# Output stores of a Fourier layer moved from SyncE's queue to ScalarE's, at fixed places among its activations

## The chip, the cores and the metric

The kernel runs on one core of a Trainium2 chip. The metric is the device time of one execution in microseconds (us). Each time is given as the median of several runs; a profiled execution of the same kernel gives the trace from which all rows below come.

## The reference

One layer of a Fourier neural operator on an image batch of 16 x 64 channels x 256 x 256, all float32:

```python
x_ft = jnp.fft.rfft2(x, axes=(-2, -1))
top = jnp.einsum('bixy,ioxy->boxy', x_ft[:, :, :MX, :MY], w1)      # 16 x 16 low modes, complex
bot = jnp.einsum('bixy,ioxy->boxy', x_ft[:, :, H - MX:, :MY], w2)
out_ft = zeros; out_ft[:, :, :MX, :MY] = top; out_ft[:, :, H - MX:, :MY] = bot
x_spec = jnp.fft.irfft2(out_ft, s=(H, W), axes=(-2, -1))
x_loc = jnp.einsum('oi,bixy->boxy', conv_w, x) + conv_b[None, :, None, None]
h = jax.nn.gelu(x_spec + x_loc + x, approximate=False)
# group norm: 32 groups of 2 channels, mean and variance over the whole image
return (h - mu) / jnp.sqrt(var + EPS) * gn_w + gn_b
```

## The kernel before

The program has three stages. The forward stage reads all 16 images once and forms their low modes; the middle stage mixes the modes over channels; the inverse stage, from about 1000 us to the end, reads each image a second time, adds the inverse transform, applies Gelu and group norm, and writes the output. The change touches the inverse stage alone.

**Tiles and the ring.** An image lies in SBUF as 128 partitions, split into TILES = 16 tiles of 128 x 2048 float32, 1 MiB each. Tile t of image b has the running number k = 16b + t. All tiles pass through a ring of RING = 20 slots: tile k sits in slot k mod 20, as input, then as Gelu output, then as normalized output, all in place. Its slot is free again when its store has landed, and the next tile in it is k + 20, that is, tile t + 4 of the next image. The slots carry the names `x_tiles` (4 of them) and `home` (16).

**TensorE (PE).** Per tile it runs two groups of 1024 columns. Each group multiplies the tile by `mix` (L516) and adds the inverse transform along the row (L520, from `row_modes`) into one half of `ps_main`. Ahead of every even tile stands one inverse transform along the column (`kh_inverse`, L488) for the slice of rows after the present one. Before a tile, PE waits until its load has landed (`ring_in`, in `pixels`). In tile 1 of an image stand two small matmuls for the group norm of the image before, `group_mean` (L495) and `group_spread` (L501), with half of tile 1's first group between them.

**ScalarE (ACT).** Per tile two Gelus (L613), one for each group, each waiting for PE's group (`pre`); at every even tile also four casts of `ps_slice` into `row_modes` (L601).

**VectorE (DVE).** Per tile four statistics (L716), one `norm` (L694) of a tile of the image before, and at every even tile four subtractions for `row_modes` (L690). The norm of tile t + 2 of the image before is done in tile t of this image (LEAD = 2); the norms of tiles 0 and 1 stand ahead of tile 0. Between two images stands the chain that turns statistics into scale and shift (L719 to L730), through PE and GpSimd (POOL).

**GpSimd (POOL).** Copies of parts of `row_modes` (L779, L783), a permutation of the modes, and one power per image (L770).

**SyncE (SP).** Its program issues all DMAs of the inverse stage, in this order per image: the four fetches of modes (L357), then for t = 0 to 15 the store of tile t (wait for its `norm`, L369, then issue, L370) and the load into the slot of tile t - 1 (wait for that store's landing, L329, then issue, L330). The order is written out by hand; each wait holds what is behind it on SP.

Of the kernel before, what the change touches and what calls it, by code (L numbers as in the profile page):

```python
# [25 lines left out]
B, C, H, W = 16, 64, 256, 256  # L26
# [23 lines left out]
TILE = 2048  # L50
# [9 lines left out]
TILES = HH * W // TILE  # L60
# [10 lines left out]
PHASES = 5  # L71
# [70 lines left out]
def fno_layer(nc, x, w1_re, w1_im, w2_re, w2_im, conv_w, conv_b, gn_w, gn_b, const, out):  # L142
    ctx = ExitStack()
    with ctx:
# [6 lines left out]
        def sem(name):  # L151
            return ctx.enter_context(nc.semaphore(name))
# [36 lines left out]
        ring = xs + [home[:, t, :] for t in range(TILES)]  # L189
# [53 lines left out]
        rstd_done = sem("rstd_done")  # L243
        normed = sem("normed")
        sp_turn = sem("sp_turn")
        stored = [sem(f"stored{i}") for i in range(RING)]


        def at_ring(b, t):

            i, j = (0, b) if isinstance(b, int) else b
            b = PHASES * i + j
            return b, (TILES * j + t) % RING, RING // PHASES * i + (TILES * j + t) // RING

        x_a = x.rearrange("b (g t c) (p r) w -> p b g t c (r w)", g=SETS, c=PAIR, r=2)
        x_b = x.rearrange("b c h w -> b (c h w)").rearrange("b (p n) -> p b n", p=P)
        out_b = out.rearrange("b c h w -> b (c h w)").rearrange("b (p n) -> p b n", p=P)
# [14 lines left out]
        def _(sp):  # L272
# [63 lines left out]
            for j in range(STORES):  # L336
# [3 lines left out]
                first = MX_STORE * j if j < STORES // 2 else SLOTS - MX_STORE * (j - STORES // 2 + 1)  # L340
# [21 lines left out]
            fetch_modes(0)  # L362


            def store(b, t):

                b, r, _ = at_ring(b, t)
                sp.wait_ge(normed, TILES * b + t + 1)
                sp.sem_inc(sp_turn, 1)  # L369
                sp.dma_start(out_b[:, bass.ds(b, 1), t * TILE:(t + 1) * TILE]  # L370
                             .rearrange("p a n -> p (a n)"), ring[r]).then_inc(stored[r], 16)

            for t in range(NX, TILES):
                load(0, t)
                if t == 2 * NX:
# [5 lines left out]
            def next_load(b, t):  # L381

                b = (0, b) if isinstance(b, int) else b
                t += RING
                b = (b[0], b[1] + t // TILES)
                if not isinstance(b[0], int) or PHASES * b[0] + b[1] < B:
                    load(b, t % TILES)

            def stores_and_loads(b, more):

                if more:
                    n = at_ring(b, 0)[0]
                    sp.wait_ge(permuted, 2 * JJ * (n + 2))
                    sp.sem_inc(sp_turn, 1)
                    fetch_modes(n + 2)
                for t in range(TILES):
                    store(b, t)
                    if t:
                        next_load(b, t - 1)
                next_load(b, TILES - 1)  # L400

            stores_and_loads(0, True)
            with sp.Fori(0, 2) as i:
                for j in range(1, PHASES + 1):
                    stores_and_loads((i, j), True)
            for j in range(1, PHASES + 1):
                stores_and_loads((2, j), 2 * PHASES + j < B - 2)
            for r, done in enumerate(stored):
                sp.wait_ge(done, 16 * ((B * TILES - r - 1) // RING + 1))

# [143 lines left out]
        def _(act):  # L554
# [45 lines left out]
                    src = ps_slice[32 * q:32 * q + 32, jj, :].rearrange("p (j r s) -> p j r s", j=8, s=2)  # L600
                    nc.scalar.copy(dst, src).then_inc(high, 1)  # L601

            def image(image, last):
                b = at_ring(image, 0)[0]
                for t in range(TILES):
                    r = at_ring(image, t)[1]
                    nxt = t // SL_TILES + 1
                    if t % 2 == 0 and not (last and nxt == SL):
                        high_parts(b + nxt // SL, nxt % SL, t % SL_TILES // 2)
                    for g in (2 * t, 2 * t + 1):  # L610
                        act.wait_ge(pre, GROUPS_B * b + g + 1)
                        o = g % 2 * GRP
                        nc.scalar.activation(ring[r][:, o:o + GRP],  # L613
                                             ps_main[:, 2 * (g % 2):2 * (g % 2) + 2, :].rearrange("p a n -> p (a n)"),
                                             ACT.Gelu, bias=params[:, 0:1]).then_inc(gelu, 1)

            act.wait_ge(setup_done, 5)

# [3 lines left out]
                nc.scalar.copy(modes[:, o, 0:MY], raw[:, 0, o]).then_inc(first_real, 1)  # L622
            for jj in range(JJ):
                high_parts(0, 0, jj)
            image(0, False)
            with act.Fori(0, 2) as i:
                for j in range(1, PHASES + 1):
                    image((i, j), False)
            for j in range(1, PHASES + 1):
                image((2, j), j == PHASES)  # L630


        @block.vector
        def _(dve):
# [38 lines left out]
            for g in range(1, 8 * STORES, 2):  # L673
                j, xx = g // 8, g // 2 % MX_STORE
# [17 lines left out]
            def norm(image, t):  # L692
                _, r, _ = at_ring(image, t)
                nc.vector.tensor_scalar(ring[r], ring[r], scale, shift, ALU.mult, ALU.subtract).then_inc(normed, 1)  # L694

            def before(image):
                return (image[0], image[1] - 1) if isinstance(image, tuple) else image - 1

            def image(image, first, last):

                b = at_ring(image, 0)[0]
                if not first:
                    for t in range(LEAD):
                        norm(before(image), t)
# [123 lines left out]
```

## Time and profile before

| | |
|---|---|
| median of 3 runs | 2569.24 us (2565.42 to 2573.49) |
| profiled execution, its own time | 2570.55 us |
| its span, first to last instruction | 2568.8 us |
| busy PE / DVE / ACT / POOL | 2174.9 / 1733.2 / 1040.3 / 692.0 us |
| bytes moved | 837.14 MB, 326 GB/s over the span |
| stores and loads of the inverse stage | 256 and 256, 1 MiB each |

A busy share is an average over the three stages, so the rows below are taken by stage and by image. A wait row says which engine's instruction waited, for whom, how long in all, how many times, and the longest. A DMA's landing time runs from its issue until its completion is counted; it holds the time it stood behind other transfers.

### The profile page before, as it was taken

How to read it: one execution, taken by the hardware profiler on the slowest of the kernel's cores; microseconds unless marked ns; L12 is line 12 of the kernel's file. 1: busy time of each engine (PE TensorE's matmuls, PEld its weight loads, DVE VectorE, ACT ScalarE, POOL GpSimd, SP SyncE). 2: the span in 40 equal slices, each digit the busy share in tenths (PEclk: the TensorE clock that was granted, in tenths of full speed). 3: DMA queues.
4: the chain of work that ended last, by engine and by line, in shares of the span. 5: the costliest groups of instructions: out<-in, count | busy, mean ns of one | idle time of the engine just before them, and what ended most of it. 6: DMA issues, size and time to landing. Idle time of an engine off the chain costs nothing.

```text
span 2568.8 us, 31773 instructions
## 1 busy us (share of the span) xinstructions
PE 2174.9 (85%) x10308; PEld 1224.9 (48%) x10308; DVE 1733.2 (67%) x2245; ACT 1040.3 (40%) x1254; POOL 692.0 (27%) x336
## 2 busy tenths in 40 slices
PE   6867687686777989898898898988988988988982
PEld 2222232222222986565565565655655655655651
DVE  2423243233433126799899897898898898898895
ACT  0211121111212115555555554655655655655651
POOL 0000000000000004344443453453453453453440
PEclk9989899898999989999999998999999999999996
DMA  9999999999999645399998997999999999999898
GB/s 365 342 323 365 318 330 366 320 355 295 360 364 285 119 151 210 133 369 355 343 376 336 341 359 300 336 373 345 342 374 343 336 376 342 344 376 345 321 371 330
DMA packets 251083, 837.14 MB, mean 326 GB/s; under 512 B 18256, under 2 KB 51920, under 8 KB 185168
## 3 DMA queue, kind: packets, MB, share of 16 engines
q1 hardware_dynamic: 250960, 835.61, 90.3%
q8 instruction: 64, 1.05, 0.2%
q14 instruction: 59, 0.48, 0.1%
HBM read 562.91 MB, written 272.63 MB: 325 GB/s over the span
## 4 chain that ended last, share of the span: by engine, by line
PE 65%; DMA 17%; DVE 7%; issue 3%; SPq 3%; POOL 2%; ACT 1%; DVEq 0%; POOLq 0%; ACTq 0%
PE ps_main L516 31%; DMA x_tiles<-in_x 16%; PE ps_main L520 8%; PE ps_slice L488 8%; PE ps_slice L423 6%; PE ps_main L437 5%; DVE home L694 3%; SPq L280 3%; PE ps_extra L423 2%; PE ps_slice L469 2%; PE ps_main L469 2%; DVE stats L716 2%; POOL row_modes L783 2%; DVE row_modes L690 2%; DMA out<-home 1%
## 5 line engine op out<-in xcount | busy, mean ns | idle before, releaser
L516 PE MATMUL ps_main<-home,mix 128*128 128x512 f32 x1632 | 869.9, 615 | 85.8 <-POOL row_modes L783 85.4
L520 PE MATMUL ps_main<-idft_w,row_modes 128*128 128x256 f32 x2048 | 838.4, 491 | 0.0
L520 PEld LDWEIGHTS ps_main<-idft_w,row_modes 128*128 128x128 f32 x2048 | 396.3, 194 | 512.3 <-issue 512.3
L613 ACT ACTIVATE home<-ps_main,params 128x1024 f32<-128x1024 f32 x408 | 454.8, 1115 | 438.9 <-PE ps_main L520 436.7
L779 POOL CAST row_modes<-row_modes 32x2048 fp32r<-32x2048 f32 x128 | 252.7, 1974 | 1315.4 <-ACT row_modes L601 1294.9
L716 DVE BATCH_NORM_STATS2 stats<-home 128x6 f32<-128x512 f32 x816 | 506.3, 678 | 49.0 <-ACT home L613 48.5
L783 POOL CAST row_modes<-row_modes 32x2048 fp32r<-32x2048 f32 x128 | 341.1, 2665 | 310.5 <-DVE row_modes L690 302.5
L643 DVE STREAM_TRANSPOSE sums<-ps_slice 128x512 f32<-128x512 f32 x128 | 133.0, 1056 | 375.0 <-PE ps_main L437 231.4
L423 PE MATMUL ps_slice<-x_tiles,dft_h 128*64 128x512 f32 x1024 | 256.7, 630 | 136.0 <-DMA x_tiles<-in_x 136.0
L690 DVE TENSOR_TENSOR row_modes<-ps_slice,row_modes 32x512 fp32r<-32x512 f32 x512 | 352.7, 689 | 22.3 <-ACT row_modes L601 5.7
L601 ACT CAST row_modes<-ps_slice 32x512 fp32r<-32x512 f32 x512 | 308.0, 602 | 124.9 <-PE ps_slice L488 115.5
L567 ACT COPY spec<-cols 32x512 f32 x64 | 68.8, 1075 | 672.2 <-DVE cols L654 671.1
L694 DVE TENSOR_SCALAR home<-home,small 128x2048 f32<-128x2048 f32 x204 | 331.6, 1635 | 3.2
L423 PE MATMUL ps_extra<-x_tiles,dft_h 128*64 128x512 f32 x1024 | 244.5, 603 | 67.8 <-DMA x_tiles<-in_x 65.5
L516 PEld LDWEIGHTS ps_main<-home,mix 128*128 128x128 f32 x1632 | 256.0, 194 | 93.7 <-issue 58.2
L488 PE MATMUL ps_slice<-idft_h,modes 64*128 64x64 f32 x2048 | 261.9, 280 | 13.7 <-ACT modes L622 9.7
L488 PEld LDWEIGHTS ps_slice<-idft_h,modes 64*128 64x128 f32 x2048 | 244.2, 192 | 31.0 <-ACT modes L622 9.9
L516 PE MATMUL ps_main<-x_tiles,mix 128*128 128x512 f32 x416 | 225.0, 623 | 27.1 <-POOL row_modes L783 27.1
L643 DVE STREAM_TRANSPOSE sums<-ps_extra 128x512 f32<-128x512 f32 x128 | 133.1, 1056 | 152.1 <-PE ps_extra L423 151.6
L423 PEld LDWEIGHTS ps_slice<-x_tiles,dft_h 128*64 128x64 f32 x1024 | 69.4, 142 | 318.8 <-issue 278.1
L423 PEld LDWEIGHTS ps_extra<-x_tiles,dft_h 128*64 128x64 f32 x1024 | 64.8, 136 | 238.1 <-issue 202.7
L613 ACT ACTIVATE x_tiles<-ps_main,params 128x1024 f32<-128x1024 f32 x104 | 115.9, 1114 | 118.9 <-PE ps_main L520 118.3
(50 smaller groups left out, 1021.3 us busy)
## 6 DMA issues: line engine op xcount, KB each, us to landing
x_tiles<-in_x SPq DMA_DIRECT2D x512, 512.0 KB, 7.5
home<-in_x SPq DMA_DIRECT2D x204, 1024.0 KB, 8.8
out<-home SPq DMA_DIRECT2D x204, 1024.0 KB, 7.7
x_tiles<-in_x SPq DMA_DIRECT2D x52, 1024.0 KB, 8.8
out<-x_tiles SPq DMA_DIRECT2D x52, 1024.0 KB, 7.9
modes<-mixed_modes SPq DMA_DIRECT2D x64, 128.0 KB, 5.3
weights<-in_L_conv_w_re SPq DMA_DIRECT2D x3, 2048.0 KB, 19.5
weights<-in_L_conv_w_im SPq DMA_DIRECT2D x3, 2048.0 KB, 20.6
```

The lines of the kernel that those rows point to most:

```text
L423: mm = pe.matmul(ps_tile[t % TURNS][g * NF:(g + 1) * NF, :], dft_h[:, r, :], x_t[:, g, :, r, :], start=(r == 0), stop=(r == 1))
L488: mm = pe.matmul(ps_slice[:, jj, i * 64:(i + 1) * 64], w, idft_h[0:C, sl * 64:(sl + 1) * 64], start=True, stop=True)
L516: pe.matmul(bank, mix[:], ring[r][:, o:o + BANK], start=True, stop=True, skip_group_check=True)
L520: mm = pe.matmul(bank[:, a * W:(a + 1) * W], rows[sl % 2][:, row, :], idft_w[:], start=False, stop=True, skip_group_check=True)
L601: nc.scalar.copy(dst, src).then_inc(high, 1)
L613: nc.scalar.activation(ring[r][:, o:o + GRP], ps_main[:, 2 * (g % 2):2 * (g % 2) + 2, :].rearrange("p a n -> p (a n)"), ACT.Gelu, bias=par ...
L643: nc.vector.transpose(dst, src).then_inc(a_turned, 1)
L690: nc.vector.tensor_tensor(part[1], src, part[0].bitcast(F32), ALU.subtract).then_inc(low, 1)
L694: nc.vector.tensor_scalar(ring[r], ring[r], scale, shift, ALU.mult, ALU.subtract).then_inc(normed, 1)
L716: nc.vector.bn_stats(stats[:, 2 * g + k, :], ring[r][:, o:o + BANK]).then_inc(bn, 1)
L779: nc.gpsimd.tensor_copy(part[1], part[0].bitcast(F32)).then_inc(copied, 1)
L783: nc.gpsimd.tensor_copy(part[3], part[2].bitcast(F32)).then_inc(copied, 1)
```

## The change

The stores leave SP's program. In ACT's program, after the second Gelu of tile t (t at least 1) of image b stands the store of tile t - 1 of image b - 1, with its wait for `normed`; behind tile 15 stand two stores, of tiles 14 and 15. Image 0 has none, and the 16 stores of the last image stand at ACT's end. SP keeps the fetches of modes and the loads, each still behind the landing of the store that frees its slot.

```diff
-            def store(b, t):
-                b, r, _ = at_ring(b, t)
-                sp.wait_ge(normed, TILES * b + t + 1)
-                sp.sem_inc(sp_turn, 1)
-                sp.dma_start(out_b[:, bass.ds(b, 1), t * TILE:(t + 1) * TILE]
-                             .rearrange("p a n -> p (a n)"), ring[r]).then_inc(stored[r], 16)
...
-            def stores_and_loads(b, more):
+            def loads(b, more):
...
                 for t in range(TILES):
-                    store(b, t)
-                    if t:
-                        next_load(b, t - 1)
-                next_load(b, TILES - 1)
+                    next_load(b, t)
...
+            def store(image, t):
+                b, r, _ = at_ring(image, t)
+                act.wait_ge(normed, TILES * b + t + 1)
+                act.sem_inc(act_turn, 1)
+                act.dma_start(out_b[:, bass.ds(b, 1), t * TILE:(t + 1) * TILE]
+                              .rearrange("p a n -> p (a n)"), ring[r]).then_inc(stored[r], 16)
+
-            def image(image, last):
+            def image(image, first, last):
...
                                              ACT.Gelu, bias=params[:, 0:1]).then_inc(gelu, 1)
+                    if t and not first:
+                        store(before(image), t - 1)
+                if not first:
+                    store(before(image), TILES - 1)
...
+            for t in range(TILES):
+                store((2, PHASES), t)
```

On ACT, in an image of the loop, four Gelus of two tiles stood in a row before. A REGISTER_ALU computes a wait's value, an ISA row is a semaphore instruction with its wait.

```order
L611 REGISTER_ALU
L613 ACTIVATE x_tiles<-ps_main,params 128x1024 [waits pre]
L611 REGISTER_ALU
L613 ACTIVATE x_tiles<-ps_main,params 128x1024 [waits pre]
L611 REGISTER_ALU
L613 ACTIVATE x_tiles<-ps_main,params 128x1024 [waits pre]
L611 REGISTER_ALU
L613 ACTIVATE x_tiles<-ps_main,params 128x1024 [waits pre]
```

The same place of the changed program; Gelu is L614 there.

```order
L612 REGISTER_ALU
L614 ACTIVATE x_tiles<-ps_main,params 128x1024 [waits pre]
L612 REGISTER_ALU
L614 ACTIVATE x_tiles<-ps_main,params 128x1024 [waits pre]
L599 REGISTER_ALU
L601 ISA [waits normed]
L601 DMA out<-x_tiles 128x2048
L612 REGISTER_ALU
L614 ACTIVATE x_tiles<-ps_main,params 128x1024 [waits pre]
L612 REGISTER_ALU
L614 ACTIVATE x_tiles<-ps_main,params 128x1024 [waits pre]
L599 REGISTER_ALU
```

A wait for `normed` and a store now stand behind every second Gelu, and ahead of the next tile's Gelus.

On SP, in an image of the loop, before: the store of a tile stands between the loads of two slots.

```order
L370 ISA [waits normed]
L370 DMA out<-home 128x2048
L330 ISA [waits stored12]
L330 DMA home<-in_x 128x2048
L368 REGISTER_ALU
L370 ISA [waits normed]
L370 DMA out<-home 128x2048
L330 ISA [waits stored13]
L330 DMA home<-in_x 128x2048
```

The same place of the changed program, where a load is L334.

```order
L334 ISA [waits stored12]
L334 DMA home<-in_x 128x2048
L334 ISA [waits stored13]
L334 DMA home<-in_x 128x2048
L334 ISA [waits stored14]
L334 DMA home<-in_x 128x2048
```

The loads keep their order and their waits; nothing stands between them but the fetches of modes, once per image.

## Rows read from the trace of the kernel before

**Rows 1.** First line of the profile's page: span and instructions.

```profile
span 2568.8 us, 31773 instructions
```

**Rows 2.** PE's waits in the inverse stage, 1160 to 2520 us: total, times, longest.

```profile
PE ps_main L516 <- POOL row_modes L783: 101.4, 14, 8.7
...
PE ps_main L516 <- DMA home<-in_x: 0.5, 1, 0.5
```

**Rows 3.** One image by engine (image 3): us, busy of each (instructions), granted clock, DMA share, GB/s.

```profile
1351.90:1448.60 96.70, 89.56 (x390) 56.00 (x388) 88.94 (x119) 54.93 (x66) 44.57 (x21) 0.95 0.92 344
```

**Rows 4.** DVE between images 2 and 3: start, us, instruction, [idle before it <- releaser].

```profile
1351.90 1.89 DVE L719 BATCH_NORM_AGGREGATE small<-stats 128x2 f32<-128x384 f32 x1
1355.94 0.16 DVE L721 TENSOR_TENSOR small<-small,ps_extra 128x1 f32<-128x1 f32 x1 [2.15 <-PE ps_extra L495]
...
1365.64 1.35 DVE L694 TENSOR_SCALAR home<-home,small 128x2048 f32<-128x2048 f32 x1
```

**Rows 5.** PE in image 3: tile 1, then the first matmul of tiles 4 to 9.

```profile
1355.63 0.28 PE L495 MATMUL ps_extra<-small,group 128*128 128x1 f32 x2
1355.77 1.11 PE L516 MATMUL ps_main<-home,mix 128*128 128x512 f32 x2
...
1356.95 0.28 PE L501 MATMUL ps_extra<-small,group 128*128 128x1 f32 x2
...
1380.56 2.07 PE L516 MATMUL ps_main<-home,mix 128*128 128x512 f32 x2 [7.14 <-POOL row_modes L783]
...
1387.01 1.02 PE L516 MATMUL ps_main<-home,mix 128*128 128x512 f32 x2
...
1397.89 1.02 PE L516 MATMUL ps_main<-home,mix 128*128 128x512 f32 x2
...
1404.28 1.12 PE L516 MATMUL ps_main<-home,mix 128*128 128x512 f32 x2
...
1408.77 1.02 PE L516 MATMUL ps_main<-home,mix 128*128 128x512 f32 x2
```

**Rows 6.** ACT in image 3: the second Gelu of tiles 4, 5 and 6.

```profile
1387.21 1.11 ACT L613 ACTIVATE home<-ps_main,params 128x1024 f32<-128x1024 f32 x1 [1.08 <-PE ps_main L520]
...
1391.58 1.11 ACT L613 ACTIVATE home<-ps_main,params 128x1024 f32<-128x1024 f32 x1 [1.07 <-PE ps_main L520]
...
1398.09 1.11 ACT L613 ACTIVATE home<-ps_main,params 128x1024 f32<-128x1024 f32 x1 [0.94 <-PE ps_main L520]
```

**Rows 7.** SP in image 3: stores of tiles 2 and 3 and a load.

```profile
1364.17 0.35 SPq L330 DMA_DIRECT2D home<-in_x  x1
1367.14 0.33 SPq L370 DMA_DIRECT2D out<-home  x1
...
1372.19 0.33 SPq L370 DMA_DIRECT2D out<-home  x1
```

**Rows 8.** ACT's first copy of the program.

```profile
19.66 0.16 ACT L573 COPY params<-ps_main 128x3 f32<-128x3 f32 x1 [17.64 <-PE ps_main L447]
```

**Rows 9.** ACT's sequencer, line L575: ns min/median/max, first and last start.

```profile
L575 ACTq MOVE  x1: 35/35/35, 19.7 to 19.7; - x1
```

**Rows 10.** DMA issues of 1360.0 to 1360.2 us: the store at 1360.06, count, KB, us to landing.

```profile
out<-home SPq DMA_DIRECT2D x1, 1024.0 KB, 3.9
```

**Rows 11.** DMA issues of 952.4 to 952.8 us: a load with no other tile under way.

```profile
home<-in_x SPq DMA_DIRECT2D x1, 1024.0 KB, 4.9
```

**Rows 12.** DMA issues of 1359 to 1392 us, the first tiles of image 3: median landing.

```profile
out<-home SPq DMA_DIRECT2D x7, 1024.0 KB, 4.8
home<-in_x SPq DMA_DIRECT2D x6, 1024.0 KB, 7.2
```

**Rows 13.** DMA issues of 1160 to 2500 us, the inverse stage.

```profile
out<-home SPq DMA_DIRECT2D x177, 1024.0 KB, 7.2
home<-in_x SPq DMA_DIRECT2D x175, 1024.0 KB, 8.8
```

**Rows 14.** 640 to 820 us of the forward stage, columns as in rows 3.

```profile
640.00:820.00 180.00, 142.38 (x724) 47.92 (x722) 70.58 (x79) 35.08 (x48) 0.00 (x0) 1.00 0.95 343
```

More of the change, by code:

```diff
@@ L245, in fno_layer @@
         sp_turn = sem("sp_turn")
+        act_turn = sem("act_turn")
         stored = [sem(f"stored{i}") for i in range(RING)]
@@ L253, in at_ring, with before @@
             return b, (TILES * j + t) % RING, RING // PHASES * i + (TILES * j + t) // RING
+        def before(b):
+            return (b[0], b[1] - 1) if isinstance(b, tuple) else b - 1
         x_a = x.rearrange("b (g t c) (p r) w -> p b g t c (r w)", g=SETS, c=PAIR, r=2)
@@ L396, in stores_and_loads @@
                 for t in range(TILES):
-                    store(b, t)
-                    if t:
-                        next_load(b, t - 1)
-                next_load(b, TILES - 1)
-            stores_and_loads(0, True)
+                    next_load(b, t)
+            loads(0, True)
             with sp.Fori(0, 2) as i:
                 for j in range(1, PHASES + 1):
-                    stores_and_loads((i, j), True)
+                    loads((i, j), True)
             for j in range(1, PHASES + 1):
-                stores_and_loads((2, j), 2 * PHASES + j < B - 2)
+                loads((2, j), 2 * PHASES + j < B - 2)
             for r, done in enumerate(stored):
@@ L624, in _ @@
                 high_parts(0, 0, jj)
-            image(0, False)
+            image(0, True, False)
             with act.Fori(0, 2) as i:
                 for j in range(1, PHASES + 1):
-                    image((i, j), False)
+                    image((i, j), False, False)
             for j in range(1, PHASES + 1):
-                image((2, j), j == PHASES)
+                image((2, j), False, j == PHASES)
+            for t in range(TILES):
+                store((2, PHASES), t)
         @block.vector
@@ L694, in norm @@
                 nc.vector.tensor_scalar(ring[r], ring[r], scale, shift, ALU.mult, ALU.subtract).then_inc(normed, 1)
-            def before(image):
-                return (image[0], image[1] - 1) if isinstance(image, tuple) else image - 1
             def image(image, first, last):
```

## The prediction, made before the changed kernel ran

> **What bounds the kernel now.** I read the page first, then the waits of the inverse stage, then one image by engine and in order of time. The profiled execution took 2570.55 us, 1.75 us more than its span [rows 1], and 1.3 us more than the median of the three runs, 2569.24. The sum below is made against 2570.55.
>
> In the inverse stage PE waits for almost one thing only: POOL's copies into `row_modes`, 14 times, 101.4 us in all. Loads cost it 0.5 us in 1360 us [rows 2]. An image takes 96.70 us; PE is busy for 89.56 of them and DVE for 88.94 [rows 3]. The wait of 7.14 us is the one ahead of tile 4 [rows 5]; it goes back to DVE, which starts the image late because of the chain between two images, where it waits 2.15 us for PE's `group_mean` [rows 4]. From tile 4 to tile 15 PE waits for nothing. So DVE's chain, then PE's tiles 4 to 15, set an image's time, and whatever makes PE late behind tile 4 makes the image longer. A load that comes late ahead of tile 4 is mostly covered by the 7.14 us; tile 1 is an exception (below).
>
> **The change, part by part.**
>
> *What SP loses.* 256 issues of 0.33 us [rows 7], 84 us of SP's time. Nothing on PE's path waits for them (0.5 us, [rows 2]), so they are worth at most that half microsecond.
>
> *What ACT gains.* 256 waits and issues. One stands behind a Gelu that runs 1.11 us, and Gelus follow each other at 2.2 us (1387.21 to 1391.58 are two steps, [rows 6]). An issue at SP's 0.33 us fits beside the running Gelu, since it needs the sequencer and not the engine. I take nothing for it; without that cover it would be 0.33 us per tile on an engine that is idle for 42 of 96.7 us [rows 3], and still nothing.
>
> *Where the stores move.* This is the term that counts. Before, SP issued a store as soon as the norm was done: the norm of tile 2 ends at 1366.99 [rows 4], its store goes out at 1367.14 [rows 7], 0.15 us later. After, the store of tile t of the image before stands behind the second Gelu of tile t + 1, while its norm was done in DVE's tile t - 2. In image 3 the store of tile 3 went out at 1372.19 [rows 7]; its new place is the second Gelu of tile 4, at 1387.21 [rows 6], 15.0 us later. DVE's wait ends long before ACT's place, so the new wait for `normed` itself costs nothing.
>
> The store's landing lets SP issue the load into its slot, for the tile four ahead: the store of tile 3 frees the slot of tile 7 of the present image. So from now on a loop closes: second Gelu of tile u, store, landing, load, landing, PE's tile u + 3. Its budget is read from one image. For tile 7: from the second Gelu of tile 4 at 1387.21 to PE's first matmul of tile 7 at 1397.89 are 10.68 us. For tile 8: 1391.58 to 1404.28, 12.70 us. For tile 9: 1398.09 to 1408.77, again 10.68 [rows 5, 6]. Odd tiles have 10.68, even ones 12.70, as `kh_inverse` stands ahead of an even tile.
>
> What must fit is D = Gelu's start to store issue + store S + landing to load issue + load L. The first is not in the trace, as ACT issues no DMA before. ACT's sequencer goes on when a waiting instruction starts, not when it ends: the copy of L573 starts at 19.66 after 17.64 us of waiting [rows 8], and the sequencer's next instruction, L575, runs at 19.7 [rows 9]. So I take SP's 0.15 us; the upper bound is the Gelu's end, 1.11 us. From the lone store's landing (issued at 1360.06, landed 3.9 later at 1363.96 [rows 10]) to the load at 1364.17 [rows 7] are 0.21 us.
>
> S and L are the unknown. Alone they take 3.9 and 4.9 us [rows 10, 11], sum 8.8. In the first third of an image, with about two transfers under way, the medians are 4.8 and 7.2 [rows 12], sum 12.0. Over the whole stage they are 7.2 and 8.8 [rows 13], sum 16.0, because loads run ahead as far as the ring lets them and queue. After, 16 stores and 16 loads per image have to pass as before, but a load can no longer run ahead. With the sum at 13.4 and an image of 105 us, 16 x 13.4 / 105 = 2.0 transfers are under way on average; with the stage's 16.0 and 96.7 us it is 2.6 now. So the sum lies nearer the first third than the stage: 12.0 + a third of 4.0 = 13.4. D = 0.15 + 0.21 + 13.4 = 13.8.
>
> D is over both budgets, but stalls help each other. A stall at an odd tile lengthens the budget of the next two tiles by as much, since the Gelu that starts their loop lies ahead of it. So even tiles get 12.70 plus the stall and are met, and for two odd tiles in a row the stalls add up to D - 10.68 = 3.1 us, however they are split. Odd tiles behind the wait at tile 4 are 7, 9, 11, 13 and 15. Tile 1 of the next image counts too: its first half group stands between `group_mean` at 1355.63 and `group_spread` at 1356.95 [rows 5], so a late load of tile 1 delays DVE's chain, from which the image starts. Tile 3 doesn't: its store is one of two behind tile 15, a tile earlier. That makes three pairs an image, 9.3 us.
>
> Images 1 to 15 do this, the last one without a following tile 1: 44.5 pairs x 3.1 us = 138 us.
>
> *Not charged.* The clock: behind the wait of 7.14 us the first pair of matmuls takes 2.07 us, later ones 1.02 [rows 5], half speed for a while; but in 640 to 820 us PE is busy 142 of 180 us, in short waits for loads, at a granted clock of 1.00 [rows 14], the 2.4 GHz level; stalls of 1 to 3 us should leave it there. The program's end: the last image's norms and stores stand as before, on an idle ACT instead of SP.
>
> Sum: 2570.55 + 138 = 2708 us.
>
> **The rivals.**
>
> *Transfers become as short as alone (not slower).* With the loads no longer running ahead, a store may find the DMA engines empty, and the two queues may pass each other. It decides at S + L = 10.68 - 0.36 = 10.3 us; 3.9 + 4.9 = 8.8 would be under it, no tile would wait, and the time stays at 2570 us; the gain is bounded by PE's 0.5 us. Against it: 32 MiB in 96.7 us already run at 344 GB/s and a DMA share of 0.92 [rows 3]; four transfers in each two tiles leave hardly a moment with only one under way.
>
> The Trainium skill, "Trace Analysis: Perfetto Trace Analysis", section DMA Optimizations, counsels one engine's queue for inputs and another's for outputs, to spread them more freely. Its "DMA: Bandwidth & Descriptors", section Issuing engines are not separate DMA queues, says that DMAs of all engines run on the same 16 DMA engines and that issuing from several only saves issue time. By the first the change would help, by the second alone it would be worth nothing; [rows 2] leaves at most 0.5 us to either, and neither speaks of the later place.
>
> *ACT's sequencer runs ahead.* If it passed waiting Gelus, a store would be issued as soon as its norm is done and the instructions between allow it; two tiles earlier gives 10.88 us more budget, no stall, and 2570 us. [Rows 8, 9] speak against it: the sequencer stood still behind one waiting copy. The Trainium skill, "Advanced Engine Details and Errata", section Engine Queue Depths, gives ScalarE a queue of 8 instructions; by that, eight rows of ACT's program, two tiles, could lie between the store and the Gelu at work. The trace doesn't agree where an instruction waits for a semaphore.
>
> *Transfers stay as long as now.* S + L = 16.0, D = 16.4, 5.7 us a pair: 44.5 x 5.7 = 253 us, 2823 us. For it: the bytes per image are the same. Against it: the backlog needs loads that run ahead.
>
> *Transfers as in the first third, 12.0.* D = 12.4, 1.7 us a pair, 76 us: 2646 us.
>
> *The store goes out at the Gelu's end.* D + 1.0: 44.5 x 4.1 = 182 us, 2753 us.
>
> **How the numbers follow.** A measurement of this kernel can tell about 0.3%, 8 us, from no change. Chances: the forecast, with S + L between 12.4 and 14.5 or the store somewhat later (2665 to 2765 us), 0.58; the first third's transfers or less, still with stalls (2580 to 2665), 0.20; the stage's transfers (2765 to 2830), 0.14; short transfers or a sequencer that runs ahead, 0.08, of which 0.02 with a gain. So slower 0.92, same 0.06, faster 0.02. The range of 8 in 10 reaches from 2615 to 2800 us: it leaves out the 0.08 below and the outer parts of the two neighbours.
>
> **What the profile of the changed kernel would show.** Right: PE waits for loads (`home<-in_x`, `x_tiles<-in_x`) some 80 to 90 times in the inverse stage, 1 to 3 us each, at tiles 7, 9, 11, 13, 15 and 1; an image takes about 106 us; stores are issued 0.1 to 0.4 us behind the start of a second Gelu, about 15 us behind their norm; store plus load land in 12.4 to 14.5 us; the clock falls only at tile 4, as now. Wrong: PE's waits for DMA stay near 0.5 us (transfers short, or stores issued ahead of their Gelu); even tiles wait too (D much over 13); Gelus start later than PE's groups end (ACT's issue is dear); or the granted clock drops in the short stalls, and their cost with it grows.

## The result: 7.6% slower

The changed kernel took 2765.59 us (median of 4 runs, 2760.02 to 2768.8); the kernel before, run beside it, 2568.62 us (4 runs). The ratio is 1.0763, 95% interval 1.0738 to 1.0788. The direction was as forecast and the time lies inside the range given, but the loss is 197 us where 138 us were forecast; the time stands at the upper edge of the forecast's own band (2665 to 2765 us).

The page of the profile after begins so (engine: busy us, share of the span, instructions):

```profile
span 2767.0 us, 31893 instructions
...
PE 2243.3 (81%) x10308; PEld 1254.2 (45%) x10308; DVE 1761.6 (64%) x2245; ACT 1041.2 (38%) x1254; POOL 682.1 (25%) x336
```

PE runs the same 10308 matmuls and is busy for 68 us longer than before (2174.9 us). So there are two losses to look for: waits, and slower running. The same 14 images, from the first `BATCH_NORM_AGGREGATE` of one image to that of another, separate them. Columns as in [rows 3]; first the kernel before:

```profile
1157.82:2520.20 1362.38, 1253.97 (x5383) 782.42 (x5381) 1241.37 (x1645) 763.25 (x888) 605.84 (x286) 0.95 0.94 349
```

The changed kernel:

```profile
1164.57:2718.44 1553.87, 1321.64 (x5383) 811.24 (x5381) 1267.68 (x1645) 764.01 (x888) 596.13 (x286) 0.92 0.83 307
```

An image took 97.3 us and takes 111.0, 13.7 us more (forecast: 9.3 more). Of the 191.5 us over 14 images 67.7 are PE's busy time (1253.97 to 1321.64, for the same 5383 instructions, the granted clock down from 0.95 to 0.92) and 123.8 are idle time of PE. The DMA engines are less busy than before, 0.83 in place of 0.94: nothing is short of bandwidth, transfers are started too late.

What PE waits for in this stretch, as in [rows 2]:

```profile
PE ps_main L509 <- POOL row_modes L787: 92.5, 14, 8.2
PE ps_main L509 <- DMA home<-in_x: 84.9, 52, 4.9
PE ps_main L509 <- DMA x_tiles<-in_x: 26.5, 15, 4.3
PE ps_main L509 <- issue: 11.7, 8, 2.2
PE ps_main L509 <- ACT home L614: 9.0, 7, 1.6
```

The wait for POOL ahead of tile 4 is there as before, once an image. New are 67 waits for loads, 111.4 us, where there was one of 0.5 us. New too are 17 waits put down to `issue` (no cause that the profile shows) and to ACT, 23.2 us with the two on `x_tiles`, which are not shown. By the trace 14 of these end 0.1 us after the landing of that tile's load, and 2 us or more after the end of the Gelu ahead, so they are waits for loads as well: 81 in all, 131 us.

One such wait, followed back in the chain of waits (start, us, what), in the image from 1389.94 to 1505.44 us:

```profile
1437.22 0.04 ACT home L614
...
1437.51 8.34 DMA out<-home
...
1446.06 6.57 DMA home<-in_x
1452.63 0.23 issue
1452.86 2.07 PE ps_main L509 x2
```

This is the loop of the forecast: a second Gelu starts at 1437.22, the store behind it goes out at 1437.51, lands 8.34 us later, the load into its slot lands at 1452.63, and PE starts on that tile. The row of 1437.22 to 1437.51 on ScalarE:

```profile
1437.22 1.11 ACT L614 ACTIVATE home<-ps_main,params 128x1024 f32<-128x1024 f32 x1 [1.07 <-PE ps_main L513]
1437.51 0.34 ACTq L601 DMA_DIRECT2D out<-home  x1
```

The store is issued 0.29 us after the Gelu starts, while it still runs (0.28 in the median of all places; 0.09 in the last five images, whose program is written out without a loop), where the forecast took 0.15. Two more loops of the same image, one at tile 1 and one at tile 13:

```profile
1383.55 8.21 DMA out<-home
1391.98 7.11 DMA home<-in_x
...
1471.47 9.32 DMA out<-home
...
1481.01 4.74 DMA home<-in_x
1485.75 0.12 issue
```

And PE in that image: tile 1 with the two matmuls of the group norm, then the start of tiles 4, 8, 11 and 13, with the wait ahead of each in brackets:

```profile
1394.00 0.28 PE L488 MATMUL ps_extra<-small,group 128*128 128x1 f32 x2
1399.21 2.07 PE L509 MATMUL ps_main<-home,mix 128*128 128x512 f32 x2 [4.94 <-DMA home<-in_x]
1401.51 0.42 PE L494 MATMUL ps_extra<-small,group 128*128 128x1 f32 x2
...
1425.27 2.07 PE L509 MATMUL ps_main<-home,mix 128*128 128x512 f32 x2 [6.11 <-POOL row_modes L787]
...
1452.86 2.07 PE L509 MATMUL ps_main<-home,mix 128*128 128x512 f32 x2 [2.46 <-DMA home<-in_x]
1455.15 1.91 PE L509 MATMUL ps_main<-home,mix 128*128 128x512 f32 x2
1457.29 1.64 PE L509 MATMUL ps_main<-home,mix 128*128 128x512 f32 x2
...
1472.81 1.12 PE L509 MATMUL ps_main<-home,mix 128*128 128x512 f32 x2 [1.66 <-DMA home<-in_x]
...
1485.87 1.12 PE L509 MATMUL ps_main<-home,mix 128*128 128x512 f32 x2 [1.91 <-DMA home<-in_x]
```

Three things stand here. Tile 1's late load keeps `group_spread` (L494) 7.5 us behind `group_mean` (L488), where [rows 5] have 1.3. Behind the waits of 4.94 and 2.46 us the pairs take 2.07 and 1.91 us, the lower level of the clock (1.2 GHz), for most of a tile; behind those of 1.66 and 1.91 us they take 1.12, the upper level. The clock granted from 1452.86 to 1457.29 is 0.50, from 1472.81 to 1475 it is 1.00. And tile 8, an even one, waits too.

The length of the wait alone does not decide the clock. At tile 10 of a later image a wait of 1.01 us is followed by the lower level; ahead of it, as ahead of every even tile, PE ran the small matmuls of `kh_inverse` (L481):

```profile
1906.22 2.00 PE L481 MATMUL ps_slice<-idft_h,modes 64*128 64x64 f32 x16
1909.23 2.07 PE L509 MATMUL ps_main<-home,mix 128*128 128x512 f32 x2 [1.01 <-DMA home<-in_x]
```

VectorE's wait for `group_spread` in the 14 images of the kernel before (total, times, longest):

```profile
DVE small L726 <- PE ps_extra L501: 12.7, 14, 0.9
```

and in those of the changed kernel, so that its chain, from which an image starts, is 46 us longer:

```profile
DVE small L730 <- PE ps_extra L494: 58.7, 14, 7.2
```

The landings from 1160 to 2700 us, after, to compare with [rows 13]:

```profile
home<-in_x SPq DMA_DIRECT2D x178, 1024.0 KB, 6.4
out<-home ACTq DMA_DIRECT2D x178, 1024.0 KB, 6.1
```

The two medians add up to 12.5 us, 16.0 before, 13.4 in the forecast. Taken tile by tile over the 14 images, the sum of a store and the load behind it has a median of 13.0 us.

### The profile page after: what moved, and what is told of

The parts are those of the page before. It is cut to its first block, busy times and chain, and to the rows that moved or that the text cites. A ratio compares the mean times of both kernels' runs of the same rounds, so it can differ in the third digit from the quotient of the medians.

```text
span 2767.0 us, 31893 instructions
## 1 busy us (share of the span) xinstructions
PE 2243.3 (81%) x10308; PEld 1254.2 (45%) x10308; DVE 1761.6 (64%) x2245; ACT 1041.2 (38%) x1254; POOL 682.1 (25%) x336
## 4 chain that ended last, share of the span: by engine, by line
PE 49%; DMA 36%; DVE 5%; SPq 3%; issue 3%; POOL 2%; ACT 1%; ACTq 0%; DVEq 0%; POOLq 0%
PE ps_main L509 22%; DMA x_tiles<-in_x 17%; DMA out<-home 9%; DMA home<-in_x 8%; PE ps_main L513 6%; PE ps_slice L416 5%; PE ps_main L430 4%; PE ps_slice L481 4%; SPq L284 3%; DMA out<-x_tiles 2%; PE ps_extra L416 2%; PE ps_slice L462 2%; PE ps_main L462 2%; DVE home L701 2%; POOL row_modes L787 2%
## 5 line engine op out<-in xcount | busy, mean ns | idle before, releaser
L509 PE MATMUL ps_main<-home,mix 128*128 128x512 f32 x1632 | 910.6, 641 | 186.6 <-DMA home<-in_x 89.0
L513 PE MATMUL ps_main<-idft_w,row_modes 128*128 128x256 f32 x2048 | 863.3, 504 | 0.0
L614 ACT ACTIVATE home<-ps_main,params 128x1024 f32<-128x1024 f32 x408 | 454.5, 1115 | 588.9 <-PE ps_main L513 587.1
L513 PEld LDWEIGHTS ps_main<-idft_w,row_modes 128*128 128x128 f32 x2048 | 409.3, 200 | 538.0 <-issue 538.0
L509 PEld LDWEIGHTS ps_main<-home,mix 128*128 128x128 f32 x1632 | 266.2, 201 | 205.4 <-issue 118.0
L701 DVE TENSOR_SCALAR home<-home,small 128x2048 f32<-128x2048 f32 x204 | 349.6, 1723 | 3.2
L509 PE MATMUL ps_main<-x_tiles,mix 128*128 128x512 f32 x416 | 234.6, 647 | 58.4 <-POOL row_modes L787 26.6
L481 PE MATMUL ps_slice<-idft_h,modes 64*128 64x64 f32 x2048 | 260.3, 278 | 11.7 <-ACT modes L627 9.4
L481 PEld LDWEIGHTS ps_slice<-idft_h,modes 64*128 64x128 f32 x2048 | 242.6, 191 | 29.0 <-ACT modes L627 9.7
L614 ACT ACTIVATE x_tiles<-ps_main,params 128x1024 f32<-128x1024 f32 x104 | 115.9, 1114 | 163.6 <-PE ps_main L513 163.2
```

The lines of the kernel that those rows point to most:

```text
L481: mm = pe.matmul(ps_slice[:, jj, i * 64:(i + 1) * 64], w, idft_h[0:C, sl * 64:(sl + 1) * 64], start=True, stop=True)
L509: pe.matmul(bank, mix[:], ring[r][:, o:o + BANK], start=True, stop=True, skip_group_check=True)
L513: mm = pe.matmul(bank[:, a * W:(a + 1) * W], rows[sl % 2][:, row, :], idft_w[:], start=False, stop=True, skip_group_check=True)
L614: nc.scalar.activation(ring[r][:, o:o + GRP], ps_main[:, 2 * (g % 2):2 * (g % 2) + 2, :].rearrange("p a n -> p (a n)"), ACT.Gelu, bias=par ...
```

## The experiments

The theory: the loss is the late place of the stores, through the loop at the odd tiles. Its rivals: ScalarE's queue itself, or the issues among the Gelus, are dear; and, for the part that the forecast missed, the lower clock behind the waits, or late loads at tiles that it took as met. Each kernel was compared with the kernel before, run beside it. The runs in one table:

| kernel | median us | ratio to before (95%) |
|---|---|---|
| stores as early as the norms allow | 2572.05 | 1.0011 (0.9997 to 1.0024) |
| stores of odd tiles one tile earlier | 2579.9 | 1.0055 (1.0037 to 1.0074) |
| all stores one tile earlier | 2594.41 | 1.0126 (1.0083 to 1.0169) |
| all half a tile earlier | 2638.98 | 1.0281 (1.0262 to 1.03) |
| only tile 4's store one tile earlier | 2738.73 | 1.0656 (1.0605 to 1.0706) |
| only tile 13's store one tile earlier | 2754.06 | 1.0732 (1.0705 to 1.0758) |
| the change | 2765.59 | 1.0763 (1.0738 to 1.0788) |
| the change with matmuls in the waits, large | 2759.72 | 1.0753 (1.0706 to 1.08) |
| the change with matmuls in the waits, small | 2765.24 | 1.0774 (1.074 to 1.0808) |
| all stores one tile later | 3201.19 | 1.2443 (1.2404 to 1.2483) |
| late stores on SyncE's queue | 3275.52 | 1.2744 (1.2719 to 1.2769) |
| kernel before with two norms deferred | 2589.17 | 1.0091 (1.0066 to 1.0117) |

### The place, one tile and half a tile earlier, one tile later

The edits differ from the changed kernel only in where the store stands in ScalarE's program. One tile earlier:

```diff
-                    if t and not first:
-                        store(before(image), t - 1)
-                if not first:
-                    store(before(image), TILES - 1)
+                    if not first:
+                        store(before(image), t)
```

> The store of tile t of the image before stands behind the second Gelu of tile t instead of tile t + 1; all stores stay on ScalarE's queue. Loop theory (the late place closes a loop store, load, tile): the budget of an odd tile grows from 10.68 to 17.07 us, of an even tile from 12.70 to 17.19, and even with the stage's landing times of before (16.0 us for store and load) the loop needs 16.6, so no tile waits: 2560 to 2580 us, loads cost TensorE under 5 us. Queue theory (two queues, or issuing on ScalarE, cost the time wherever the stores stand): 2740 to 2790 us.

Half a tile earlier (inside the loop over the two groups):

```diff
-                    if t and not first:
-                        store(before(image), t - 1)
+                        if t and g == 2 * t and not first:
+                            store(before(image), t - 1)
```

> The store of tile t - 1 stands behind the first Gelu of tile t instead of the second, 2.2 us earlier; nothing else changes. Loop theory: budgets 12.9 us (odd) and 14.9 (even) against 13.1 to 14.0 needed, 0.2 to 1.1 us per pair of odd tiles, 10 to 50 us in all, with hardly a loss of clock: 2580 to 2640 us. Queue theory: 2740 to 2790 us, as the queues and the issues are the same.

One tile later (and two stores at the end of an image):

```diff
-                    if t and not first:
-                        store(before(image), t - 1)
+                    if t > 1 and not first:
+                        store(before(image), t - 2)
```

> The store of tile t - 2 stands behind the second Gelu of tile t (three stores behind tile 15): a tile later than in the changed kernel. Loop theory: the loop now spans two tiles and needs 4.6 + 11.5 to 13.1 us where two tiles of TensorE take 10.88, for six pairs of tiles an image: 470 to 615 us over before, and 60 to 150 more from a lower clock: 3080 to 3330 us. Queue theory: about 2766 us, since the place would not matter.

Measured: 2594, 2639 and 3201 us. The last was met; the second lies at the upper end of what the loop gives, the first 14 us above its end, with 10.7 us of waits for loads where under 5 were expected. PE's waits for loads into `home`, from 1160 us on, one tile earlier:

```profile
PE ps_main L509 <- DMA home<-in_x: 10.0, 9, 2.4
```

half a tile earlier:

```profile
PE ps_main L509 <- DMA home<-in_x: 34.0, 34, 3.6
```

and one tile later, to 3155 us:

```profile
PE ps_main L509 <- DMA home<-in_x: 308.5, 106, 10.0
```

With those into `x_tiles` they are 10.7, 41.5 and 387.6 us. With the same queue, the same 256 issues and the same engines, the time ranges over 600 us with the place alone. A tile earlier the loop still ends late 10 times, and PE is busy for 12.8 us longer than before, so that it is not quite free.

### The queue without the late place

Here each store stands on ScalarE's queue, at the first place behind its norm.

```diff
-                    if t and not first:
-                        store(before(image), t - 1)
-                if not first:
-                    store(before(image), TILES - 1)
+                    if not first and t <= SL_TILES:
+                        store(before(image), t)
+                    if not first and SL_TILES <= t < TILES - 1:
+                        store(before(image), t + 1)
```

> All stores on ScalarE's queue, at fixed places as early as the norms allow: the store of tile t behind the second Gelu of tile t up to tile 4, there also that of tile 5, then the store of tile t + 1 behind tile t. Loop theory: from tile 9 on the loop has about 22 us for 15 to 16.6 needed, so the 10.7 us of waits for loads that were left with the store one tile earlier vanish: 2560 to 2580 us, the same as before within 0.4%. Rival (the 26 us that were left there are the price of ScalarE's issues or of two queues): 2585 to 2600 us.

Measured: 1.0011 (0.9997 to 1.0024), no difference. PE's waits for loads, 1160 to 2720 us:

```profile
PE ps_main L509 <- DMA home<-in_x: 3.3, 2, 3.1
```

So 256 issues on ScalarE and a second queue cost and bring nothing that can be measured, as the forecast had put them at nothing. The advice of the Trainium skill, "Perfetto Trace Analysis", section DMA Optimizations, to issue inputs and outputs from different engines, does not show in this run: in this kernel, with these places, the split by itself is worth nothing that can be measured.

### The late place without ScalarE's queue

The kernel before, all transfers on SyncE, with the store of tile t held until PE has done the groups of tile t + 1 of the next image, and the load into its slot right behind.

```diff
+                if late:
+                    sp.wait_ge(pre, GROUPS_B * b + GROUPS_B + 2 * min(t + 2, TILES))
+                    sp.sem_inc(sp_turn, 1)
...
                     store(b, t, late)
-                    if t:
-                        next_load(b, t - 1)
-                next_load(b, TILES - 1)
+                    next_load(b, t)
```

> The kernel before, all transfers on SyncE's queue, but each store waits for what the second Gelu of tile t + 1 waits for (TensorE's group) and the load into its slot stands right behind it; the last image's stores are not delayed. Loop theory (the place, not the queue): the same loop as in the changed kernel, and SyncE's own order adds store landing plus 0.7 us as a floor per tile: 2740 to 2850 us. Queue theory: 2560 to 2600 us, since nothing is issued on ScalarE.

Measured: 3275.5 us, far above both. In one program a store waits for the landing of the one before it, because the load between them does. SP's issues show it:

```profile
1407.28 0.33 SPq L330 DMA_DIRECT2D home<-in_x  x1
1407.99 0.35 SPq L373 DMA_DIRECT2D out<-home  x1
1416.33 0.33 SPq L330 DMA_DIRECT2D home<-in_x  x1
1417.04 0.35 SPq L373 DMA_DIRECT2D out<-home  x1
```

A store takes 8.1 us to land in the median, and the chain of waits goes from store to store: one every 9.0 us, 16 of them 144 us an image. This kernel has a new bound of its own and does not measure the change; what it shows is that a late place costs time without ScalarE's queue too, and more where the loads share the queue and the program with the stores. What ScalarE's queue adds at the late place it can't tell.

### Does the lower clock make the missing 59 us?

Matmuls whose result nobody uses fill part of the waits, so that PE does not stand still: five ahead of tiles 7, 9, 11, 13, 15 and in tile 1,

```diff
+            def filler():
+                for _ in range(5):
+                    pe.matmul(ps_extra[:, 1, 0:P], mix[:], mix[:], start=True, stop=True)
...
+                    if t % 2 and t > SL_TILES + 2 and not first:
+                        filler()
```

> The changed kernel with five small matmuls (mix times mix, 128 x 128, about 1.1 us together, their result unused) ahead of tiles 7, 9, 11, 13, 15 and, behind group_mean, of tile 1, where TensorE waits for loads anyway. Clock theory (some 68 us of the loss are matmuls at half clock behind the short waits): the filler keeps TensorE busy in the waits, so the granted clock of 1160 to 2700 us rises from 0.92 towards 0.95 and the time falls to 2690 to 2730 us. Rival (the waits alone make the loss, or clock lost in a wait is hidden by the next wait): 2760 to 2785 us, clock up or not.

and then fewer, ahead of tiles 8, 11 and 13 and in tile 1:

```diff
+            def filler(n):
+                for _ in range(n):
+                    pe.matmul(ps_extra[:, 1, 0:P], mix[:], mix[:], start=True, stop=True)
...
+                    if t in (8, 11, 13) and not first:
+                        filler(3)
```

> The changed kernel with less filler than before, put where its waits are surest: three small matmuls (0.7 us) ahead of tiles 8, 11 and 13, four (0.9 us) in tile 1 behind group_mean; their result is unused. Clock theory (some 4 us of an image's 13.7 are matmuls at half clock behind short waits, and the first filler only gave as much back as it took itself): 2735 to 2755 us, TensorE's waits for loads down by about the filler's own 3 us an image. Rival (time lost at half clock is made up by shorter waits): 2760 to 2770 us.

Measured: 2759.7 and 2765.2 us, the time of the change. For the smaller one, the busy times of the page:

```profile
PE 2274.5 (82%) x10698; PEld 1291.0 (47%) x10698; DVE 1763.7 (64%) x2245; ACT 1041.3 (38%) x1254; POOL 682.7 (25%) x336
```

The filler itself, in the groups of instructions (busy us, mean ns of one):

```profile
L521 PE MATMUL ps_extra<-mix 128*128 128x128 f32 x390 | 55.9, 282 | 0.0
```

And PE's waits for loads, 1160 to 2720 us:

```profile
PE ps_main L509 <- DMA home<-in_x: 63.7, 58, 5.1
PE ps_main L509 <- DMA x_tiles<-in_x: 22.9, 16, 4.4
```

Without the filler PE is busy 2274.5 - 55.9 = 2218.6 us, 24.7 less than in the change: some of the lower clock was given back. The waits fell from 111.4 to 86.6 us. Together 49.5 us less against 55.9 us of filler: it took the room that it made. So the expectations of the clock theory (2690 to 2730 for the larger filler, 2735 to 2755 for the smaller) missed, the times are those of the rival, and these two runs can't say what the clock alone is worth, since the filler was not free.

### Single tiles, and the odd ones alone

Three kernels move some stores one tile earlier and leave the others. That of tile 13, which frees the slot of the next image's tile 1:

```diff
-                    if t and not first:
+                    if t and t != 14 and not first:
                         store(before(image), t - 1)
+                    if t == 13 and not first:
+                        store(before(image), t)
```

> One store per image, that of tile 13, stands one tile earlier (behind the second Gelu of tile 13 with the store of tile 12, instead of behind tile 14), which frees the slot of tile 1 of the next image; the other fifteen stores stand as in the changed kernel. Theory: tile 1 is dear because group_spread stands behind its first half group, so that a late load delays VectorE's chain between two images; over before, the tile starts at tiles 1 and 2 are later by 2.7 and 1.2 us per image, together 3.9, and 15 images make 58 us. Expected 2700 to 2725 us, with VectorE's wait for group_spread back from 58.7 us to under 25 us. Rival: the loads set the pace, and what tile 1 saves is waited for at the tiles behind it: 2750 to 2770 us.

That of tile 4, which frees the slot of tile 8 (the same edit with 5 and 4 for 14 and 13):

> One store per image, that of tile 4, stands one tile earlier (behind the second Gelu of tile 4 with the store of tile 3, instead of behind tile 5), which frees the slot of tile 8; the other fifteen stores stand as in the changed kernel. Theory: each late tile costs its own excess; that of tile 8, an even tile that the prediction left out, is 1.3 us per image, 20 us in 15 images: expected 2740 to 2752 us. Rival: the stall moves to tile 7, whose store then stands beside another, or to tile 9: 2760 to 2775 us.

Those of all odd tiles:

```diff
-                    if t and not first:
+                    if t % 2 and not first:
                         store(before(image), t - 1)
-                if not first:
-                    store(before(image), TILES - 1)
+                        store(before(image), t)
```

> Behind the second Gelu of every odd tile t stand the stores of tiles t - 1 and t; behind even tiles none. Against the changed kernel the stores of even tiles keep their places and those of odd tiles stand one tile earlier, which frees the slots of the odd tiles, 7, 9, 11, 13, 15 and 1, earlier by one tile, 4.4 to 6.5 us. Theory of the prediction: only odd tiles lack time in their loop, so the 9.8 us per image found at odd tiles go, and most of what follows them: 2590 to 2640 us, with waits for loads under 40 us in place of 111. Rival: two stores at once lengthen their landing by as much as the place gives, and the even tiles take over the stalls: 2700 to 2770 us.

*Tile 13's store early:* 2754 us, 12 us less than the change, where the theory of single tiles expected 40 to 65 less. The rival holds. VectorE's wait for `group_spread` did go back as expected (15 images here):

```profile
DVE small L732 <- PE ps_extra L494: 19.6, 15, 7.1
```

but PE's waits for loads did not go with it (1160 to 2720 us):

```profile
PE ps_main L509 <- DMA home<-in_x: 80.4, 49, 4.6
PE ps_main L509 <- DMA x_tiles<-in_x: 20.3, 16, 3.9
```

100.7 us in place of 111.4. The load of tile 15 now stands beside two stores, its landing went from 6.1 to 9.0 us in the median, and the steps to tiles 15 and 0 are 1.7 and 1.1 us longer in the mean. What tile 1 saves is in part waited for at tile 15, whose load runs beside the two stores: PE's waits there are 35 us in place of 9.

*Tile 4's store early:* 2738.7 us, 27 us less, just under what the theory of single tiles expected (2740 to 2752); tile 8 no longer waits. So a tile taken alone gave what that theory said here, and not at tile 1.

*All odd tiles' stores early:* 2579.9 us, lower than expected; it is 14 us over the kernel before, where the change is 197, though all stores of even tiles stand where the change put them. PE's waits for loads, 1160 to 2720 us:

```profile
PE ps_main L509 <- DMA home<-in_x: 0.9, 1, 0.9
```

The landings, 1160 to 2700 us:

```profile
out<-home ACTq DMA_DIRECT2D x192, 1024.0 KB, 6.1
home<-in_x SPq DMA_DIRECT2D x178, 1024.0 KB, 5.1
```

PE's busy time is 2179.2 us, close to the 2174.9 before the change, so the slower running went with the waits. The even tiles meet their loop with the places of the change: in the change they wait because of the late stores of the odd tiles, with which a load takes 6.4 us to land, and 5.1 here. Of what is left the trace shows 9 us in the 14 images, 7 of them PE's busy time.

### Can the start of an image be shortened?

A trial for a kernel faster than both, on the kernel before: the norms of tiles 2 and 3 stand behind the subtractions of tile 2, so that POOL's copy for tile 4 comes earlier.

```diff
-                    if not first and t + LEAD < TILES:
+                    if not first and t == LEAD:
+                        for u in range(LEAD):
+                            norm(before(image), LEAD + u)
+                    if not first and LEAD <= t < TILES - LEAD:
```

> The kernel before, stores on SyncE's queue, with one change on VectorE: the norms of tiles 2 and 3 stand behind the subtractions of tile 2 instead of ahead of them, so that the rows for tile 4 are ready some 4 us sooner. Reading of the profile before (VectorE's chain and TensorE's tiles 4 to 15 set an image's time, loads have slack): TensorE's wait ahead of tile 4 falls from 7.1 to 3 us; VectorE has 2.5 us of waits at an image's end to give, so 2 to 3 us an image come back: 2520 to 2545 us. Rival (loads and stores bound the image, 0.92 DMA share): 2560 to 2575 us.

Measured: 2589.2 us, slower by 0.9%. PE's waits, 1160 to 2540 us:

```profile
PE ps_main L516 <- POOL row_modes L786: 82.2, 28, 4.8
```

The wait at tile 4 is shorter, but there are 28 waits in place of 14 [rows 2]: the copies for tile 8 are late now. Neither expectation was met. These waits did fall, by 19.2 us in all, and yet the kernel is slower, because PE is busy for 34.5 us longer (2174.9 before):

```profile
PE 2209.4 (86%) x10308; PEld 1240.4 (48%) x10308; DVE 1756.7 (68%) x2245; ACT 1041.7 (40%) x1254; POOL 699.1 (27%) x336
```

Behind all 14 waits at tile 4 and 13 of the 14 at tile 8 the first pair of matmuls is slow (over 1.5 us, against 1.12 at the upper clock). One wait cut into two, together shorter, cost more in slower running than it gave back. No kernel of this study was faster than the kernel before.

## Why the prediction was right in direction and short in size

*The move to ScalarE's queue at no cost:* as predicted. The run with early places shows 1.0011 with all 256 issues on ScalarE. *What the kernel is bound by:* no run speaks against VectorE's chain and PE's tiles, with loads that have slack; but the trial with two norms deferred, which built on that reading, missed.

*The loop:* as predicted. The chain of waits runs through it, second Gelu, store, landing, load, landing, PE. The forecast had 80 to 90 waits for loads, 1 to 3 us each; there are 81 in 14 images, 1.6 us in the mean.

*The odd tiles:* right as the cause, shown by the run that moves only their stores. "So even tiles get 12.70 plus the stall and are met" failed as a description: counted along the chain over the 14 images, with the waits that the profile gives to other causes, 42 loops end in a wait, 29 of them at odd tiles (11 at tile 1, 8 at tile 13) and 13 at even ones (8, 10, 12, 14). Even tiles that wait were one of the forecast's own signs of being wrong. At tile 8 the store runs beside the load for tile 7 and takes 8.34 us in the image shown, with 6.57 for its own load.

*The size of the loop:* the term S + L was taken as 13.4 us (12.0 and a third of 4.0 are 13.3); its median is 13.0 tile by tile. But a loop that ends in a wait is a long one: over the 42 on the chain the store takes 7.3 us and the load 6.9 in the mean, 14.2 together. From the Gelu's start to PE's, the 29 at odd tiles take 14.5 us, 3.8 over their budget (10.68, at tile 1 10.82); the 13 at even tiles 15.4, 2.7 over 12.70. Added up loop by loop that is 146 us for 14 images. The forecast had 42 pairs of odd tiles at 3.1, 130 us. That the two come so near is in part luck: the forecast's 42 pairs are 84 loops of which each two share a stall, and its even tiles cost nothing. The store goes out 0.28 us behind its Gelu in place of 0.15, and the 0.1 us or more from the load's landing to PE were left out.

*The step that failed is the clock,* under "Not charged": "stalls of 1 to 3 us should leave it there". 191.5 - 146 = 45 us of the 14 images lie in the stretches of the chain between the loops. In these stretches PE is busy for 48 us longer than in the same stretches of the kernel before; the other 20 of its 67.7 us lie inside the loops, where transfers cover them. Two stretches of the image shown, from PE's start on a tile to the Gelu that starts the next loop, columns as in [rows 3]:

```profile
1452.86:1471.19 18.33, 18.29 (x64) 10.69 (x64) 13.27 (x17) 8.09 (x11) 8.61 (x5) 0.85 0.77 287
1485.87:1497.06 11.19, 11.15 (x48) 6.91 (x48) 9.12 (x14) 5.78 (x7) 2.90 (x2) 1.00 0.95 348
```

The same two in the kernel before:

```profile
1404.28:1419.85 15.57, 15.57 (x66) 9.59 (x66) 15.29 (x23) 10.42 (x14) 9.67 (x5) 1.00 1.01 381
1430.53:1441.61 11.08, 11.08 (x51) 7.02 (x50) 10.92 (x16) 6.88 (x9) 4.79 (x3) 1.00 0.97 360
```

The one in which the granted clock is 0.85 in place of 1.00 is 2.76 us longer, the one at 1.00 keeps its length. The forecast carried over a granted clock of 1.00 from the forward stage [rows 14] to another stage with other work between its waits; it had named a clock that drops in the short stalls as a sign of being wrong. So the trace shows that these 45 us are, in sum, slower running. How much of them a full clock would give back is not shown: the two runs with filler gave back part of the busy time and no time, and a run that holds the clock at no cost was not found. What is shown is that both losses go when the odd tiles' loop is given time.

*The rivals.* The short transfers are out by the landings, and the sequencer that runs ahead of waiting Gelus by the issues: of the 240 stores that stand behind a Gelu all but one went out after that Gelu had started. The one, at 1635.55, went out 1.16 us ahead of its Gelu, while ScalarE was still at four casts (1633.21 to 1635.68) and PE's groups for both Gelus were done. The Trainium skill, "Advanced Engine Details and Errata", section Engine Queue Depths, has ScalarE's queue hold 8 instructions; here no store went out ahead of a Gelu that still waited for PE; the one store shows that a Gelu which has its data, and only stands behind other work, is passed. The stage's transfers (16.0 us, 2823 us) are out as well: the sum is 13.0. A store at the Gelu's end (2753 us) comes near in time and is wrong in its mechanism: 0.28 us, not 1.11.

## What to carry to other kernels

A transfer whose issue is moved into the program of a computing engine takes over that engine's order: before moving it, follow what its landing releases, add up issue, landing, next issue and next landing, and compare the sum with the time to the place where the data is wanted. Where the sum is near the budget, move only the transfers that have the smaller budget: here seven stores of sixteen, one tile earlier, gave back 183 of 197 us. Price such a loop by the long transfers, not by the median, and charge the slower running that can follow a stall, of which two short ones may cost more than one long one.

## What the runs showed of the hardware

- A store of 1 MiB took 3.9 us with no tile ahead of it (another store followed 1.1 us before it landed) [rows 10], 6.1 in the median on its own queue with loads under way, and 8.1 right behind a load in the same queue (late stores on SyncE's). A load took 4.9 us with no tile ahead of it, though others were issued behind it [rows 11], and 5.1 in the kernel whose stores go out in pairs, at 347 GB/s: with the loop on time, loads land almost as fast as that, though the same bytes pass per image.
- ScalarE issues a DMA that stands behind a Gelu 0.28 us after that Gelu starts (0.09 in the last five images), while it still runs. A Gelu that waits for PE holds the issue back; one that only stood behind casts did not (1635.55).
- In the inverse stage of the changed kernel the matmuls behind a wait of 2.46 us at tile 8 and of 1.01 us at tile 10 ran at the 1.2 GHz level and those behind one of 1.91 us at tile 13 at 2.4 GHz, while the forward stage keeps 2.4 GHz with 142 of 180 us busy [rows 14]. What decides between them these runs do not settle.
